# Graph attention with residual and layer norm: chunk 1's first weight third loaded and multiplied right behind chunk 0's first third

**Profiler page.** The page is one execution under the profiler, slowest core; times in us unless marked ns, Lnnn a source line. Parts: engine busy times, 40 slices in busy tenths (PEclk is TensorE's granted clock), DMA queues, the critical chain, the costliest instruction groups (busy, mean ns, idle before and its releaser), DMA issues.

```text
span 89.4 us, 2392 instructions; the slowest of 8 cores (88.1 to 89.4 us)
## 1 busy us (share of the span) xinstructions
PE 80.2 (90%) x752; PEld 69.2 (77%) x752; DVE 62.5 (70%) x288; ACT 66.2 (74%) x244; POOL 60.2 (67%) x77
## 2 busy tenths in 40 slices
PE   5980999999999999999999999989999999999600
PEld 5940878678998878898888889969999989889400
DVE  0070754930279979704999679999999989988850
ACT  5241833999998699958999999988998289424630
POOL 3000004459999999999594599993866989788850
PEclk9999999999999999999999999999999999999995
DMA  1868998799991001200002231000210402022434
GB/s 12 294 173 241 223 277 106 186 338 289 326 377 49 0 15 52 66 0 0 7 7 60 64 89 33 11 4 7 72 52 7 111 7 88 7 92 88 148 127 165
DMA packets 7696, 9.54 MB, mean 107 GB/s; under 512 B 1412, under 2 KB 6020, under 8 KB 7684
## 3 DMA queue, kind: packets, MB, share of 16 engines
q1 hardware_dynamic: 7684, 9.39, 35.6%
HBM read 7.73 MB, written 1.65 MB: 105 GB/s over the span
## 4 chain that ended last, share of the span: by engine, by line
PE 61%; POOL 11%; DVE 9%; DMA 7%; issue 6%; SPq 1%; POOLq 1%; ACT 0%; DVEq 0%
PE ps_proj L388 12%; PE ps_proj L389 11%; PE ps_proj L390 11%; PE ps_probsT L463 9%; DMA neg_scores<-w_qk 7%; PE ps_scores L451 6%; PE ps_proj L402 5%; DVE neg_scores L771 4%; POOL rstd L318 4%; PE ps_o L470 3%; POOL shift L322 2%; PE ps_o L402 2%; POOL var_eps L313 2%; PE ps_probsT L402 2%; POOL z L327 1%
## 5 line engine op out<-in xcount | busy, mean ns | idle before, releaser
L621 ACT ACTIVATE probs<-neg_scores,neg_max 128x128 f32<-128x128 f32 x96 | 37.2, 394 | 1.1 <-DVE neg_max L771 1.1
L771 DVE CUSTOM_DVE_ANT_0 neg_scores<-ps_scores,adj_sb 128x128 f32<-128x128 f32 x96 | 21.4, 284 | 3.0 <-PE ps_scores L451 3.0
L630 ACT ACTIVATE probsT<-ps_probsT 128x512 f32<-128x512 f32 x24 | 14.2, 591 | 6.4 <-PE ps_probsT L463 6.1
L275 POOL TENSOR_TENSOR folded<-neg_scores 128x512 f32<-128x512 f32 x12 | 15.5, 1288 | 4.8 <-DVE neg_max L771 4.8
L621 ACT ACTIVATION_READ_ACCUMULATOR probs<-neg_scores,neg_max 128x1 f32 x96 | 18.5, 193 | 0.0
L388 PE MATMUL ps_proj<-w_hi,xT_hi 128*128 128x384 f32 x48 | 17.3, 361 | 0.0
L390 PE MATMUL ps_proj<-w_lo,xT_hi 128*128 128x384 f32 x48 | 16.2, 337 | 0.0
L389 PE MATMUL ps_proj<-w_hi,xT_lo 128*128 128x384 f32 x48 | 16.1, 336 | 0.0
L463 PE MATMUL ps_probsT<-ident,probs 128*128 128x128 f32 x96 | 14.8, 277 | 0.0
L463 PEld LDWEIGHTS ps_probsT<-ident,probs 128*128 128x128 f32 x96 | 11.3, 140 | 2.5 <-issue 0.6
L290 POOL TENSOR_TENSOR w_lo<-folded,w_hi 128x768 fp32r<-128x768 f32 x1 | 1.9, 1853 | 13.1 <-ACT w_hi L603 13.1
(11 more groups left out here) (78 smaller groups left out, 145.3 us busy)
## 6 DMA issues: line engine op xcount, KB each, us to landing
xb<-x_rows SPq DMA_DIRECT2D x2, 768.0 KB, 16.3
out<-z SPq DMA_DIRECT2D x8, 192.0 KB, 1.9
weightT<-weight_rest SPq DMA_DIRECT2D x20, 64.0 KB, 2.1
neg_scores<-x_turned SPq DMA_DIRECT2D x3, 256.0 KB, 3.3
neg_scores<-w_qk SPq DMA_DIRECT2D x6, 128.0 KB, 6.3
x_raw<-x_turned SPq DMA_DIRECT2D x1, 768.0 KB, 13.9
probsT<-w_v SPq DMA_DIRECT2D x1, 576.0 KB, 9.7
z<-w_o SPq DMA_DIRECT2D x1, 576.0 KB, 14.5
```

The source lines that it names most:

```text
L275: pool.tensor_tensor(half[:, heads], neg_scores[b % 2][:, heads, 0:N // 2], neg_scores[b % 2][:, heads, N // 2:N], ALU.add).then_inc(halve ...
L621: ex = act.activation(probs[:, s % PROBS, j, :], neg_scores[n][:, h, :], ACT.Exp, bias=neg_max[n][:, h:h + 1], scale=-1.0, accum_out=prob_ ...
L630: act.activation(probsT[:, s % PROBS_T, :, :].rearrange("p j n -> p (j n)"), ps_probsT[:, :], ACT.Copy).then_inc(pT_done, 1)
L771: op = dve.tensor_tensor_reduce(neg_scores[n][:, h, :], ps_scores[j][:, i * N:(i + 1) * N], adj_sb[:, G, :], -2.0, NEG_INIT, ALU.add, ALU.min,
```

**Timings so far.**

| | before |
|---|---|
| median of 3 runs | 92.13 us (90.9 to 100.03) |
| profiled execution, its own time | 91.19 us |
| its span on the slowest core (core 3) | 89.4 us (88.1 to 89.4 over the cores) |
| TensorE busy | 80.2 us, 90% of the span |
| ScalarE busy | 66.2 us, 74% |
| VectorE busy | 62.5 us, 70% |
| GpSimd busy | 60.2 us, 67% |
| chain that ended last | TensorE 61%, GpSimd 11%, VectorE 9%, DMA 7%, "issue" 6% |
| of it, the loads of `w_qk` | 7% |

**Reference program.**

```python
q = (x @ Wq.T).reshape(b, n, 12, 32)
k = (x @ Wk.T).reshape(b, n, 12, 32)
v = (x @ Wv.T + bv).reshape(b, n, 12, 32)
scores = einsum('bqhd,bkhd->bhqk', q, k) * 384 ** -0.5 + (adj + adj)[:, None]
scores = where(any(scores != 0, axis=-1, keepdims=True), scores, -inf)
p = nan_to_num(softmax(scores, axis=-1))
out = einsum('bhqk,bkhd->bqhd', p, v).reshape(b, n, 384) @ Wo.T + bo
result = layernorm(x + out)
```

**Change tried.** The third (1, 0) of the weights is loaded third instead of after all of `x` and chunk 0, and its rounding on ScalarE, its subtraction on VectorE and its block of matmuls on TensorE come right behind those of (0, 0). The first scores then follow directly on the block (0, 2). The semaphore counts go by the new order.

```diff
+    w_parts = [(0, 0), (1, 0), (0, 1), (0, 2), (1, 1), (1, 2)]
...
         def w_count(t, c):
 
-            return CK * t + c + 1
+            return w_parts.index((t, c)) + 1
...
-            for c in range(CK):
-                load_x0(c)
-                load_w(0, c)
-            for c in range(CK):
-                load_w(1, c)
+            load_x0(0)
+            load_w(0, 0)
+            load_w(1, 0)
+            load_x0(1)
+            load_w(0, 1)
+            load_x0(2)
+            load_w(0, 2)
+            load_w(1, 1)
+            load_w(1, 2)
             load_adj(0)
...
-                pe.wait_ge(*(w_third_split, 1) if t == CK - 1 else (w_split, w_count(t, CK - 1)))
+                pe.wait_ge(*(w_third_split, 1) if t == CK - 1 else (w_split, len(w_parts)))
...
             warm_up(WARM)
             project_first(0, 0)
+            project_first(1, 0)
             project_first(0, 1)
             project_first(0, 2)
-            project_first(1, 0)
             scores(0)
...
             x0_high(0)
             w_high_part(0, 0)
+            w_high_part(1, 0)
             x0_high(1)
             w_high_part(0, 1)
             x0_high(2)
             w_high_part(0, 2)
-            w_high_part(1, 0)
...
             x0_low(0)
             w_low(0, 0)
+            w_low(1, 0)
             x0_low(1)
             w_low(0, 1)
             x0_low(2)
             w_low(0, 2)
-            w_low(1, 0)
             keep_k(0, 0)
```

**Estimate beforehand.** TensorE was taken as bound by arrivals around the change; 1.4 - 0.53 - 0.75 gave scores 0.1 us earlier, the rest only shifting. From a median of 92.13 us and lower runs it forecast 91.6 us, within 90.5 to 92.8.

**Effect.** The edit cost 1.7% of the run time.

| | before | after |
|---|---|---|
| time | 90.83 us median of 6 (90.47 to 100.03) | 92.29 and 92.44 us |
| ratio | | 1.0169, 95% interval 1.0097 to 1.024 |
| profiled execution, its own time | 91.19 us | 92.29 us |
| its span on the slowest core | 89.4 us (core 3) | 90.5 us (core 5) |
| TensorE busy | 80.2 us, 90% | 80.8 us, 89% |

The median of all six executions after is 100.72 us because in four of them cores of one or both dies ran at a lower clock; executions like those, and any over 1.5% above a kernel's fastest, are left out of every ratio here, so this first ratio rests on two executions of the changed kernel.

What follows compares the result with a forecast made beforehand.

Steps and rivals of the forecast that it cites:

- its sign: At the first scores on TensorE: they and all behind them were to come 0.1 us earlier.
- The three terms: Ahead of the first scores: 1.4 us gained by the moved block, less 0.53 us for later loads and 0.75 us for k's copy.
- The 128 KB in front of x's second and third third: In the load queue: x's later thirds and chunk 0's other weights come 128 KB later, an estimated 0.53 us at 249 GB/s.
- The copy of k: Ahead of the scores: the moved block no longer covers this copy, so about 0.75 us of it stands bare.
- The block of 1.4 us: Chunk 1's first third on TensorE moves into the gap before chunk 0's second block, gaining 1.4 us if its weights land in time.
- the prediction's sum: At the first scores: 1.4 - 0.53 - 0.75, or scores 0.1 us earlier.
- The rival with x behind the stall: x's second third is rounded late, chunk 0's two blocks run in series: scores 0.9 us later, some 92.6 us; no separate chance.

**Why the prediction was wrong.**

**What made the 1.7%.** In the profiled execution, mostly one late landing on one core. The last weight third, which ScalarE rounds ahead of the first exponentials, reached core 5 at 16.05 us, where the other seven cores round it at 12.74 to 14.19; TensorE waited 1.06 us for the exponentials behind it, and the span became 90.5 us where the next longest was 89.4. By these spans the landing is an estimated 1.1 of the 1.5 us that the first measurement shows; the rest is about what the change costs an ordinary core. With the load of that third put behind the 576 KB of w_v, seven of eight cores showed the same wait (0.90 to 2.08 us) and the first transposes of the probabilities came at 18.26 us on the mean. The late landing is not an effect of the change that can be shown: exactly the same loads and bytes stand ahead of this third before and after, and in two more profiles of the changed kernel it was rounded by 15.15 us on all 16 cores. Nor are late cores a mark of the change: of the executions in which every core's mean clock stayed above 0.94, 5 of 21 with the change and 11 of 52 without it took over 93 us. Repeated, the change measured 1.0035 (0.9998 to 1.0072) and 1.0046 (0.9978 to 1.0114), neither clear of no change. Of the first measurement's other execution, at 92.44 us, there is no trace; what lengthened it stays open.

**What the change itself costs.** About half a microsecond on an ordinary core. Over all executions, cores at a lowered clock left out, the median span of a core is 88.5 us before and 88.95 and 89.0 in the two repeats of the change. The start of the first transposes, which a span ends 71.9 to 72.8 us behind on 63 of the 64 cores profiled, has a median of 16.27 us in two profiles before and 16.92 in three after: 0.65 us later. The prediction had the scores, and all behind them, 0.1 us earlier, so its sign was wrong, and the ratios of the repeats agree with a small loss without proving one.

**The three terms, one by one.** The prediction took 1.4 us of gain for the block (1, 0) moved into TensorE's wait, and took off 0.53 us for later loads and 0.75 us for the copy of k that the block no longer covers.

- The 128 KB in front of x's second and third third, taken as 0.53 us: this is the step that failed. They cost 1.1 us. With the loads alone in the new order the median start of the first transposes was 17.37 us, 1.10 later than before, and chunk 0's second weight third was rounded at 8.19 us on the mean of the cores (7.08 before, 8.09 with the whole change). The 0.53 us came from a rate of 249 GB/s on one core behind 6.5 us. But x's second third lands ahead of that: ScalarE rounded it at 5.76 us on the mean before. From 4.0 to 5.5 us the eight cores moved only 71 to 188 GB/s, 131 on the mean, and from 6.0 to 7.5 again 297; at 131 GB/s the 128 KB are an estimated 1.0 us. Counted in steps of 0.1 us, as if the loads passed one behind the other, the 128 KB behind x's second third took 1.07 us on the mean of the cores before, and the next 128 KB only 0.54. That this slow stretch is the reason is worked out from the rates; no run varied it.
- The copy of k, taken as 0.75 us: slightly small. TensorE stood 0.87 or 0.88 us ahead of the first scores on all 8 cores. With the old order of loads and only the scores moved ahead of the block (1, 0), the median start of the transposes was 17.23 us, 0.96 later than before, and the ratio 1.0081.
- The block of 1.4 us: right, as far as the costs add. The two losses above make 2.06 us and the whole change costs 0.65, so the block gave back 1.41 us.

With 1.1 and 0.9 for the two losses the prediction's sum is 1.4 less 1.1 less 0.9, or 0.6 us later, which is what the traces show. This is one check and not two, as the 1.41 us is the same sum solved for the block.

**The rival with x behind the stall.** The prediction named as a way to end slower that x's second third lands late, needs its rounding then, and moves the scores by 0.9 us. This is what happened: ScalarE rounds that third at 7.43 us on the mean after, 5.76 before, and on six of the eight cores the weight third is rounded right behind it (four before). The price was smaller, because the early block fills most of that wait: the scores start 0.38 us later on the mean of the first profiles and 0.65 later by the medians of all five. So the rival and the term of 0.53 us are the same late load, priced twice, and the sum carried the lower price.

**The range** was set from a spread of three times, and both the median and the slowest core depend on the last landing among eight cores. The kernel before has such tails too: in both of its profiles core 3 waited for chunk 0's second weight third, 2.38 and 3.27 us. With three more executions the median before came to 90.83 us instead of 92.13, so the forecast of 91.6 us stood on a level that was too high; that 92.29 and 92.44 us lie within its 90.5 to 92.8 is owed to that and to a late core, not to the sum. The Trainium skill, "DMA: Bandwidth & Descriptors", section "Why a DMA increments its semaphore by 16 and not by 1", says that a load counts as landed only when every one of up to 16 DMA engines has delivered its part. No run here separates the engines, so whether one of them is the late one stays open.

**What to carry to other kernels.**

When a kernel's start waits for loads, price a load moved forward by the rate of the stretch that it moves into, on all cores, and check it by the later landing of everything behind it; a block moved into the gap must also be counted as the cover that it gave to a copy elsewhere. Find the one point behind which nothing changes (here the first transposes) and compare its start over all cores and several profiles. The slowest of eight cores tells of the latest landing first, and of the change only after that, so two executions cannot carry a verdict of 1.7%.

**What the runs showed of the hardware.**

The same load lands very differently on eight cores of one execution: w_third between 12.7 and 16.1 us, chunk 0's second weight third between 6.4 and 8.5 us in the profile before, with the engines running the same program.

The rate at the start of the kernel is not even. In the profile before, the mean of the eight cores was 294 GB/s from 2.5 to 4.0 us, 131 from 4.0 to 5.5 and 297 from 6.0 to 7.5, while loads that had been started were still under way; the other seven profiles show the same dip in their means (109 to 141 GB/s). What makes it stays open.

A wait of TensorE can cost more than its length. After waits of 2.21, 2.84 and 3.27 us with the loads late, and of 2.08 us with the last weight third late, the granted clock was 0.62, 0.63, 0.62 and 0.56 on the mean of the next 3.75 to 4.1 us. In the first of these cases it was 0.50 from 11.4 to 14.4 us, and matmuls of 512 columns started 0.43 us apart instead of 0.23, the level of 1.2 instead of 2.4 GHz. Yet TensorE waited 2.38 us on core 3 before, and 2.52 us on one core with the loads alone in the new order, and kept 1.00 for the next 4 us. The Trainium skill, "TensorE: Matmul & The Clock Gate", Part 1, says that the clock has these two levels and that recent activity decides between them; in these rows it fell after some waits and not after others of like length. This is a part of why the slowest core is so much slower than the rest when a load is late.
